# Setup work in another order, the root table loaded behind the last exponentials, and turned rows evicted high part first

## The diff under test

On VectorE, `x_rows` of the third chunk goes behind the first two `values_low`, `row_inverse(0)` and `row_max(1)`; the statistics of the fourth chunk are split around `values_low(0, 3)` and `rope(6)`; in the loop `values_low(1, m)` goes to the end of the softmax of the same `m`. ScalarE, GpSimd and the issuing queue take the matching orders. The table load of Sqrt goes from the end of the loop to behind the exponentials of tile 31. Each turned tile of the first chunk is evicted in two instructions, high then low, and the half products start on the high part. TensorE's filler matmuls at the end of attention are 30 in place of 8, and no longer wait for `x_row`.

```diff
@@ -264,7 +264,7 @@
 
         idents = sem("idents")
         ga_first, half_ready = sem("ga_first"), sem("half_ready")
-        half_ident = sem("half_ident")
+        half_ident, high_turned = sem("half_ident"), sem("high_turned")
         steps = sem("vector_steps")
         asteps = sem("scalar_steps")
         psteps = sem("tensor_steps")
@@ -596,26 +596,26 @@
             values_scale()
             x_stats(2 * TPC + 2)
             x_stats(2 * TPC + 3)
-            x_rows(2 * TPC, 3 * TPC)
             values_low(0, 0)
             values_low(0, 1)
             row_inverse(0)
             row_max(1)
+            x_rows(2 * TPC, 3 * TPC)
             rope(4)
             row_inverse(1)
             values_low(0, 2)
             rope(5)
+            x_stats(3 * TPC)
+            x_stats(3 * TPC + 1)
             values_low(0, 3)
             rope(6)
-            for n in range(3 * TPC, 4 * TPC):
-                x_stats(n)
+            x_stats(3 * TPC + 2)
+            x_stats(3 * TPC + 3)
             x_rows(3 * TPC, 4 * TPC)
 
             for m in range(TILES):
                 for t in softmax_at(m):
                     row_max(t)
-                if 0 < m < NH + 1:
-                    values_low(1, m - 1)
                 if m > 1:
                     furthest(m - 2)
                 if m > 0:
@@ -624,6 +624,8 @@
                     rope(m + HEAD_AHEAD)
                 for t in softmax_at(m):
                     row_inverse(t)
+                if m < NH:
+                    values_low(1, m)
                 if m + 4 * TPC < TILES:
                     x_stats(m + 4 * TPC)
                     if m % TPC == TPC - 1:
@@ -1054,16 +1056,16 @@
             exps(0)
             values_high(0, 0)
             values_high(0, 1)
+            exps(1)
+            probs_high(0)
+            values_high(0, 2)
             act.wait_ge(steps, marks[f"row{2 * TPC}"])
             norm_row(2 * TPC)
             norm_row(2 * TPC + 1)
-            probs_high(0)
-            exps(1)
+            values_high(0, 3)
             norm_row(2 * TPC + 2)
-            values_high(0, 2)
             norm_row(2 * TPC + 3)
             probs_high(1)
-            values_high(0, 3)
 
             for m in range(TILES):
                 if m + ROW_AHEAD < TILES:
@@ -1072,6 +1074,8 @@
                     norm_row(m + ROW_AHEAD)
                 for t in softmax_at(m):
                     exps(t)
+                if TILES - 1 in softmax_at(m):
+                    nc.scalar.activation(ca, ident[:, 0:BATCH], ACT.Sqrt)
                 if m < NH:
                     values_high(1, m)
                 if m > 0:
@@ -1085,15 +1089,15 @@
                 if gate_turn(m, 3):
                     gate_high(*gate_turn(m, 3))
             deviations(TILES - 1)
-            nc.scalar.activation(ca, ident[:, 0:BATCH], ACT.Sqrt)
             root_of("var_h", "root_var_h", rb, ra)
             act.wait_ge(q_ready, at(TILES - 1))
             nc.scalar.activation(IDH, ident, ACT.Copy).then_inc(half_ident, 1)
             for n in range(TPC):
                 act.wait_ge(turned, at(n))
-                nc.scalar.activation(XT[:, 0, :, :, n * P:(n + 1) * P],
-                                     banks[TURN_B[n]][:, :].bitcast(F16).rearrange("p (a k t) -> p a k t", a=2, k=KD),
-                                     ACT.Copy).then_inc(ld_xt[n], 16)
+                both = banks[TURN_B[n]][:, :].bitcast(F16).rearrange("p (a k t) -> p a k t", a=2, k=KD)
+                cols = slice(n * P, (n + 1) * P)
+                nc.scalar.activation(XT[:, 0, 0, :, cols], both[:, 0], ACT.Copy).then_inc(high_turned, 1)
+                nc.scalar.activation(XT[:, 0, 1, :, cols], both[:, 1], ACT.Copy).then_inc(ld_xt[n], 16)
 
 
             def take_mm(c, o, up=False, late=False):
@@ -1320,7 +1324,11 @@
 
                 cols = slice(half * (CHUNK // 2), (half + 1) * (CHUNK // 2))
                 i = 0
-                for a, x_part in ((0, 0), (0, 1), (1, 0)):
+                pe.wait_ge(high_turned, 2 * half + 2)
+                for a, x_part in ((0, 0), (1, 0), (0, 1)):
+                    if x_part:
+                        pe.wait_ge(ld_xt[2 * half], 16)
+                        pe.wait_ge(ld_xt[2 * half + 1], 16)
                     for k in range(KD):
                         last = nc.tensor.matmul(banks[o][:, cols], W[:, W_AT[o], a, k, :], XT[:, 0, x_part, k, cols],
                                                 start=i == 0, stop=i == 3 * KD - 1)
@@ -1337,26 +1345,23 @@
                         last = nc.tensor.transpose(bank[:, a, k, :], XHL[:, n, a, k * P:(k + 1) * P], IDH)
                 last.then_inc(turned, 1)
 
+            pe.wait_ge(ld_wg[0], 4 * 16)
+            pe.wait_ge(roped, at(TILES - 2))
+            keep_running(30, W[:, 0, 0, 0, :], W[:, 0, 0].rearrange("p k c -> p (k c)"), 0)
             pe.wait_ge(half_ident, 1)
             pe.wait_ge(h_ready, at(TILES - 1))
-            pe.wait_ge(ld_wg[0], 4 * 16)
-            pe.wait_ge(steps, marks["x_row"])
-            keep_running(8, W[:, 0, 0, 0, :], W[:, 0, 0].rearrange("p k c -> p (k c)"), 0)
             row_to_columns(0)
             keep_running(3, W[:, 0, 0, 0, :], W[:, 0, 0].rearrange("p k c -> p (k c)"), 0)
             row_to_columns(1)
             keep_running(3, W[:, 0, 0, 0, :], W[:, 0, 0].rearrange("p k c -> p (k c)"), 0)
+            half_product(0, 0)
             row_to_columns(2)
-            pe.wait_ge(ld_xt[0], 16)
-            pe.wait_ge(ld_xt[1], 16)
-            half_product(0, 0)
+            half_product(1, 0)
             row_to_columns(3)
-            for o in range(1, MM):
+            for o in range(2, MM):
                 if o == 4:
                     pe.wait_ge(ld_wg[1], 4 * 16)
                 half_product(o, 0)
-            pe.wait_ge(ld_xt[2], 16)
-            pe.wait_ge(ld_xt[3], 16)
             for o in range(MM):
                 half_product(o, 1)
             for o in range(MM, OT):
@@ -1471,15 +1476,14 @@
             for n in range(1, TPC):
                 row_low(n)
             masks()
+            pool.wait_ge(steps, marks["kr"])
             for n in range(TPC, 2 * TPC):
                 row_low(n)
-            row_low(2 * TPC)
-            row_low(2 * TPC + 1)
             normalise(0)
             probs_low(0)
-            row_low(2 * TPC + 2)
             normalise(1)
-            row_low(2 * TPC + 3)
+            for n in range(2 * TPC, 3 * TPC):
+                row_low(n)
             probs_low(1)
             for m in range(TILES):
                 if m + ROW_AHEAD < TILES:
@@ -1553,15 +1557,13 @@
                 row_turned(n)
             for c in range(4, CHUNKS):
                 sp.dma_start(H[:, c * TPC:(c + 1) * TPC, :], x_src[c]).then_inc(ld_x[c], 16)
-            row_turned(2 * TPC)
-            row_turned(2 * TPC + 1)
-            probs_turned(0)
+            sp.wait_ge(asteps, AS["kt1"])
+            sp.dma_start(W_RAW[0], gate_src[0]).then_inc(ld_w[0], 16)
             sp.wait_ge(roped, at(NH - 1))
             sp.dma_start(TAB[:, 0], rope_q[2]).then_inc(ld_tab[0], 16)
-            row_turned(2 * TPC + 2)
-            row_turned(2 * TPC + 3)
-            sp.wait_ge(asteps, AS["kt1"])
-            sp.dma_start(W_RAW[0], gate_src[0]).then_inc(ld_w[0], 16)
+            probs_turned(0)
+            for n in range(2 * TPC, 3 * TPC):
+                row_turned(n)
             probs_turned(1)
 
             def gate_part(o):
```

## The program it belongs to

```python
x = x + tanh(g_xattn[0]) * xattn(_layernorm(x), ctx_1024, mask, rms_scale, q_w, kv_w, out_w)
x = x + tanh(g_ffn[0]) * ffn(_layernorm(x), w_gate, w_up, w_down)

def xattn(x, mem_seq, ...):
    xn, mn = _rmsnorm(x), _rmsnorm(mem_seq)
    q = rope(xn @ q_w) * HEAD_DIM ** (-0.5)
    k, v = rope(mn @ kv_w[0]), mn @ kv_w[1]
    return (softmax(masked(q @ k.T)) @ v) @ out_w

def ffn(x, w_gate, w_up, w_down):
    x = act_qdq(x)                        # one scale, from max |x| of the whole tensor
    up = act_qdq(x @ lpbq_dequant(w_up).T)
    gate = act_qdq(x @ lpbq_dequant(w_gate).T)
    gate = act_qdq(gate * fixed_qdq_u16(sigmoid(gate)))
    return act_qdq(gate * up) @ lpbq_dequant(w_down).T
```

## Where the time went without the edit

| | before |
|---|---|
| median of three runs | 1133.89 us |
| profiled execution | 1131.75 us |
| its span in the trace | 1129.9 us |
| mean granted TensorE clock | 0.957 |
| TensorE busy (PE) | 1011.4 us, 90% |
| VectorE busy (DVE) | 868.5 us, 77% |
| ScalarE busy (ACT) | 602.1 us, 53% |
| GpSimd busy (POOL) | 139.8 us, 12% |
| PE's share of the chain that ended last | 85% |

### One profiled run, no edit

One profiled execution on the slowest core, in us unless ns is written; L12 is line 12 of the kernel. 1 busy time (PEld: TensorE's weight loads), 2 busy tenths in 40 slices (PEclk: granted clock), 3 DMA queues, 4 the chain that ended last, 5 costly groups with the idle time before them and its releaser, 6 DMA issues.

```text
span 1129.9 us, 15651 instructions
## 1 busy us (share of the span) xinstructions
PE 1011.4 (90%) x4957; PEld 499.8 (44%) x4957; DVE 868.5 (77%) x1413; ACT 602.1 (53%) x989; POOL 139.8 (12%) x132
## 2 busy tenths in 40 slices
PE   3989999998999999999999999998002999999998
PEld 2545666664744444444444444443000444444443
DVE  6788879755788898877688889999899955445551
ACT  5466677756333233333899996766799322111220
POOL 1345565653000000000000000000000000000000
PEclk9989999999999999999999999999555999999999
DMA  9963979577676556668888862232996545444440
GB/s 280 281 145 80 232 170 207 151 167 144 192 189 181 164 179 192 183 225 248 258 304 289 299 235 112 111 148 114 249 362 223 187 186 186 161 161 155 144 160 37
DMA packets 197602, 217.26 MB, mean 192 GB/s; under 512 B 141234, under 2 KB 150706, under 8 KB 195378
## 3 DMA queue, kind: packets, MB, share of 16 engines
q1 hardware_dynamic: 196736, 216.57, 63.0%
q10 hardware_dynamic: 818, 0.13, 0.1%
HBM read 106.56 MB, written 76.55 MB: 162 GB/s over the span
## 4 chain that ended last, share of the span: by engine, by line
PE 85%; issue 8%; DVE 4%; ACT 1%; DMA 1%; POOL 0%; POOLq 0%; ACTq 0%; DVEq 0%
PE bank L1314 42%; PE bank L1387 19%; PE bank L1261 7%; PE bank L1232 6%; PE bank L1406 3%; PE bank L1249 2%; PE bank L1247 2%; PE bank L1325 1%; PE bank L1197 1%; PE bank L1202 1%; PE bank L1244 1%; DMA arena<-in_L_xattn_rms_scale 1%; DVE arena L397 0%; DVE arena L537 0%; ACT arena L985 0%
## 5 line engine op out<-in xcount | busy, mean ns | idle before, releaser
L1314 PE MATMUL bank<-arena 128*128 (+1 forms) x2232 | 481.9, 379 | 0.0
L1314 PEld LDWEIGHTS bank<-arena 128*128 128x128 f16 x2232 | 218.4, 98 | 263.1
L1387 PE MATMUL bank<-arena 128*128 128x512 f16 x1008 | 217.7, 379 | 0.0
L1113 ACT ACTIVATE arena<-bank,arena 128x512 f32<-128x512 f32 x180 | 124.7, 701 | 153.4 <-PE bank L1314 122.9
L1387 PEld LDWEIGHTS bank<-arena 128*128 128x128 f16 x1008 | 98.6, 98 | 118.9
L1178 ACT ACTIVATE arena<-arena 128x1024 int16<-128x1024 f32 x42 | 48.3, 1149 | 160.0 <-DMA arena<-up_scratch 130.7
L900 DVE SCALAR_TENSOR_TENSOR arena<-arena 128x1024 int16<-128x1024 int16 x47 | 60.2, 1280 | 73.7 <-ACT arena L1178 73.3
L1197 PE MATMUL bank<-arena 128*128 128x512 f16 (+1 forms) x45 | 14.9, 489 | 88.6 <-DVE arena L864 83.0
L1232 PE MATMUL bank<-arena 128*128 128x512 f16 x384 | 90.3, 387 | 3.4 <-DVE arena L537 3.4
L1261 PE MATMUL bank<-arena 128*128 128x512 f16 x384 | 87.6, 379 | 0.0
L1427 POOL PARTITION_ALL_REDUCE arena<-arena x6 | 3.6, 594 | 602.5 <-DVE arena L746 259.6
(11 more groups left out here) (205 smaller groups left out, 1277.3 us busy)
## 6 DMA issues: line engine op xcount, KB each, us to landing
arena<-up_scratch SPq DMA_DIRECT2D x84, 512.0 KB, 5.0
gate_scratch<-arena SPq DMA_DIRECT2D x48, 512.0 KB, 3.8
arena<-gate_scratch SPq DMA_DIRECT2D x48, 512.0 KB, 4.9
up_scratch<-arena SPq DMA_DIRECT2D x48, 512.0 KB, 3.6
h_scratch<-arena SPq DMA_DIRECT2D x8, 1024.0 KB, 5.4
arena<-h_scratch SPq DMA_DIRECT2D x8, 1024.0 KB, 4.9
arena<-in_x SPq DMA_DIRECT2D x7, 1024.0 KB, 10.9
out<-arena SPq DMA_DIRECT2D x7, 1024.0 KB, 4.4
```

The costliest lines, as they stand in the source:

```text
L1113: nc.scalar.activation(STG[:, k % 3, o % 2, :], banks[o % MM][:, :], ACT.Copy, scale=(u_undo if up else g_undo)[:, o:o + 1]).then_inc(stg_ ...
L1314: last = nc.tensor.matmul(banks[o % MM][:, :], W[:, W_AT[o], a, k, :], XT[:, cx, x_part, k, :], start=i == 0, stop=i == 3 * KD - 1)
L1387: last = nc.tensor.matmul(banks[par * TPC + tt][:, :], part[:, par, o, tt * P:(tt + 1) * P], WD[:, o // KD, :, a, o % KD, :], start=i == 0 ...
```

## Forecast, written ahead of the run

TensorE was taken to set the end almost everywhere, busy without a gap from 80 us. Gains of 7 us in setup and 1.6 at the end of attention sum to 8.6 us: 1125.3 us, range 1121.5 to 1129.5.

## Timing with the edit

The edit saved 0.58% of the run time.

The changed kernel takes 1125.32 us (median of seven runs, 1124.33 to 1129.69) against 1133.89 us before. The ratio estimated from the executions of both is 0.9942, with a 95% interval of 0.992 to 0.9963, so the change makes the kernel faster by 0.4 to 0.8% (4 to 9 us); the ratio of the two medians alone is 0.9924. Its profiled execution, at 1128.42 us, was one of the longer ones; its span in the trace is 1126.6 us.

What follows compares the result with a forecast made beforehand.

Steps and rivals of the forecast that it cites:

- 7 us for the setup: Setup: waits and half clock removed sum to 7.7 us, less about 0.7 for new waits; likely 7 us gained.
- 1.6 for the end: End of attention: gain 2 us, less up to 1 us if the table load delays output 31; 1.6 us in the sum.
- Rope 5 and the clock behind it: Setup: rope 5 ends near 56 us, not 61; query 7 saves 3.1 us of wait and about 2.9 of clock.
- The new waits of the loop: Loop start: VectorE comes in behind TensorE with little slack; about 0.7 us of new waits taken off the setup's 7.7.
- values_low(1, 0) ahead of the block maxima: Setup: moving it ahead of a statistic and the block maxima should remove most of a 1.67 us TensorE wait.
- The chain at the end of attention: Load off the scale's chain, fillers at once, high part first: half products about 2.6 us sooner, less 0.6 for one turn.
- The table load ahead of the last probabilities: End of attention: the load, now ahead of the last probabilities, might delay output 31, costing up to 1 us.

## Looking back

### Why the time was right and the sum behind it was not

The forecast was 1125.3 us (1121.5 to 1129.5); 1125.32 was measured. The main cause was named: the new order of the setup. Alone, with the end of attention as before, it took 1123.33 us against 1132.7, 9.4 us less; the changed end of attention alone took 1132.7 us, nothing less. About a third of the setup's gain comes from one line that the forecast did not count, GpSimd's wait for the rotated keys. But the forecast had 7 us for the setup and 1.6 for the end. By the ratios the setup alone gains 10.1 us (7.7 to 12.5), so that term was too small; the end alone lies between 1.8 us faster and 1.1 us slower, and its trace shows a gain of 0.4 us from the last outputs to the first half product (25.35 us against 25.74), less 0.6 us for a turn that comes behind. The whole change gains 8.6 us by the medians and 4.2 to 9.1 us by the ratio. That the errors cancelled to 0.02 us is luck.

**Rope 5 and the clock behind it: right.** The forecast was that query 7 would no longer wait 3.13 us for rope 5 nor run at half clock. Rope 5 ended at 53.3 us and not at 61.1. Queries 6 and 7 now run as one group of 24 matmuls in 5.34 us, and the granted clock stays at full speed from 20 to 120 us, where it was 0.83 from 60 to 80. The clock was no gain by itself, though: with the changed end of attention alone the clock fell for a shorter time (query 7 took 4.12 us and not 5.30), but TensorE then waited 3.24 us and not 1.67 for VectorE, and the second value part of the second batch started at 76.58 us as before (76.57). In those two kernels VectorE's chain set that time.

**GpSimd's wait for the rotated keys: missed.** The forecast took no account of it. This new wait keeps GpSimd away while VectorE multiplies pairs of tiles: 0.28 us each, not up to 1.25. Query 4 starts 3.3 us sooner (2.3 to 3.3 us in the four kernels with the new setup and this wait), and that one line alone in the kernel before took it from 1133.31 to 1129.84 us (3.5 us). In the kernel before these operations stood in the chain ahead of the first scores, three of them three to four and a half times as long as their equals beside them.

**The new waits of the loop: mis-sized, and another mechanism.** The forecast allowed 0.7 us for VectorE's coming into the loop with little slack. TensorE was 10.75 us ahead at the second value part of the second batch, and then waited in the loop, where the kernel before never did: 2.83 us at 126 us, and 1.7 us more for the clock, in the changed kernel; 1.60 + 1.05 us, with the clock kept, in the changed kernel with the table load moved behind the last probabilities. The wait at 126 us is for the transposed row of query 16, not for VectorE. TensorE came 10.75 us sooner than before and the row only 8.5 us (its low part was done at 114.54 us, before at 123.06); the row then stood 4.2 us behind other issues of the in-order queue and landed 7.4 us after its own (before 3.7 and 6.1 us). Why the row gained less than TensorE stays open.

**values_low(1, 0) ahead of the block maxima: the wait went, and no gain shows.** The forecast's sum has 1.67 us for it. With these parts put back to their old place the kernel took 1125.09 us, against 1125.32; TensorE waited 0.91 us at 64 us and 2.75 us at 69 and then no more in the loop, 3.66 us in all against 3.62 us in the kernel with the new place and the later table load (its four waits up to the last outputs). The intervals of the times (0.2%) do not exclude a gain of 1.67 us.

**The chain at the end of attention: right, and a little larger.** The forecast was that the load off the chain, fillers at once and the high part first would start the half products 2.6 us sooner, less 0.6 us for the turn that now comes behind. From the end of the last output to the first half product the kernel before took 12.4 us (275.62 to 288.04) and the one with the changed setup alone 13.0 us (267.62 to 280.65); the one with the whole change and a later load took 9.5 us (268.00 to 277.46). That is 2.9 to 3.6 us.

**The table load ahead of the last probabilities: mis-sized.** The forecast allowed "up to 1 us"; output 31 waited 2.34 to 2.60 us in all four kernels with that load, and in one of them the clock fell for another 1.7. Loaded behind the last probabilities instead, the kernel took 1120.74 us, 4.6 us less. This also fits the order of the whole change and its setup alone (1125.32 against 1123.33 us; the ratios are 0.9942 and 0.9911, with intervals that overlap; the first half product comes at 283.02 and at 280.65 us). The load's 1.28 us stood before ScalarE's two deviations and the high part, in a chain that runs on through GpSimd (1.16 us) and a transposition (4.8 us to landing, 3.4 with the later load), and of that chain the forecast had no row. The Trainium skill, "ScalarE: Activation LUTs", section "What ACT_TABLE_LOAD costs", has 1283 ns for the load itself; the trace agrees with 1.28 us. The same section of the Trainium skill adds about 1380 ns of drain for a switch; here the trace shows none: the load starts 0.02 us after ScalarE's instruction before it, and the next one starts 1.30 us after the load began.

Not settled: from the first half product to the end of the span the changed kernel takes 843.6 us and the one with the changed setup alone 841.4. 0.6 of it is the second turn; 1.7 is the first group of 144 matmuls of the down projection. It took 32.94 us in four of the five kernels with the changed end, and 31.25 us in the fifth (the changed kernel with the low parts at their old place) and in the three with the old end. The wait ahead of it was 2.33 to 2.39 us in the former four and 1.17 to 2.07 us in the latter. Whether the change causes it can't be told.

### What to carry to other kernels

When an operation on two tiles takes several times as long as its equals beside it, look for a GpSimd operation that starts just before; a wait that keeps GpSimd back can speed up the chain. Before a fixed cost is moved off one chain, follow the chain that it lands on to its end, transfers included: here 1.28 us of table load cost 2.3 us and more, and one place further down TensorE did not wait for it. And a gain at the head of a full pipeline is worth only what the next slowest part lets through: measure it at the end of the loop, not where the wait vanished.

### What was not expected of the hardware

Waits of like length ended at different clocks. Output 31 waited 2.50 us in the changed kernel and then took 4.45 us; it waited 2.60, 2.46 and 2.34 us in three others (the changed end alone; the changed kernel without GpSimd's wait for the keys; the changed kernel with the low parts at their old place) and took 2.76. These are the rows of the windows across it, of the changed kernel and then of the one with the changed end alone: stretch, length, busy times, granted clock, DMA share, GB/s.

```profile
269.00:274.00 5.00, 4.91 (x15) 1.91 (x16) 0.42 (x1) 0.00 (x0) 0.38 (x1) 0.66 1.00 191
```

```profile
270.00:275.00 5.00, 4.32 (x21) 1.76 (x18) 3.42 (x8) 3.58 (x9) 1.16 (x1) 1.00 0.34 66
```

The clock of 0.66 is a mean of stretches at 1.2 and at 2.4 GHz. Here a fall cost 1.7 us over twelve matmuls. The executions of the changed kernel differ in the same way: five with a mean granted clock of 0.961 or 0.962 had spans of 1122.5 to 1124.2 us, and the two with 0.959, of which the profiled one is one, had 1126.6 and 1127.9 us. The waits of those that were not profiled are not known.
